# Router gate columns carried by the value and output products of a tokenizer, attention and mixture-of-experts block

## The edit

The second layer norm is linear up to a row's mean and deviation, so the gate product of h is put together from parts that other products already pass through. Gate columns are centred (their mean over the 192 rows taken away); 8 of them are put beside the value weights (4 with each half of the heads), and 8 columns Wo x Wg beside Wo. So `values` writes 388 columns where it wrote 384, and `output_product` 200 where it wrote 192; `h_all` gets 8 more columns per row. GpSimd multiplies the gate columns of the values by the first norm's deviation and adds a bias (`gate_part`), `residual` adds the output product's columns, and GpSimd multiplies by the second norm's reciprocal deviation (`logits`). The transposes of the gate's rows, the gate products and ScalarE's two copies for them go. In step 0 TensorE transposes Wo and forms Wo x Wg; in VectorE's order `gate_var(s - 2, 0)` moves from behind `keys` to ahead of `probs_turned(s - 1, 0)`. The warm-up products of the last step have other counts.

```diff
             def output_product(g):
-                    pe.matmul(PS[0:G, g, 0:D], oTh[:, g, at], woh[:, c, :], start=(c == 0), stop=False)
...
+                    pe.matmul(PS[0:G, g, 0:HW], oTh[:, g, at], woh[:, c, :], start=(c == 0), stop=False)
...
             def values(g):
...
-                    at = 2 * H * K + n * HB * V
+                    at = 2 * H * K + n * GV
...
-            def gate_rows(s):
-                for g in range(2):
-                    pe.wait_ge(s_xr[g], s + 1)
-                    for k in range(2):
-                        last = pe.transpose(PS[0:KD, 3, ...], xn2[:, g, k * KD:(k + 1) * KD], ident[0:G, 0:G])
-            def gate(s):
-                pe.wait_ge(s_xrT, s + 1)
-                for g in range(2):
-                    for k in range(2):
-                        last = pe.matmul(PS[0:G, 3, g * E:(g + 1) * E], xnT[:, k, g * G:(g + 1) * G], wg[:, k, :], ...)
+            def output_transposed():          # step 0, behind relative(1)
+                for k in range(2):
+                    for a in range(2):
+                        for c in range(3):
+                            pe.transpose(PS[:, 4 + 2 * k + a, c * 128:(c + 1) * 128],
+                                         wo[:, 3 * a + c, k * 64:k * 64 + 128], ident[:, :])
+                        last = pe.transpose(PS[:, 4 + 2 * k + a, 384:LH], boB[:, k * 64:k * 64 + 128], ident[0:G, 0:G])
+            def output_gate():                # step 0, behind values(1); content(0) waits for its copy
+                for c in range(HC + 1):
+                    pe.matmul(PS[0:n, 4, c * E:(c + 1) * E], woT[:, 0, c // 3 % 2, m], wg[:, 0, :], ...)
+                    last = pe.matmul(PS[0:n, 4, c * E:(c + 1) * E], woT[64:128, 1, c // 3 % 2, m], wg[64:128, 1, :], ...)
...
                 if not final:
                     rows_transposed(s + 1)
-                if before2:
-                    pe.wait_ge(s_v[1], s + 1)
-                    gate_rows(s - 2)
...
                     content(1)
-                if before2:
-                    gate(s - 2)
             def last_step():
-                keep_warm(8, 2)
+                pe.wait_ge(s_v[1], s + 1)
+                keep_warm(10, 2)
...
-                gate_rows(s - 1)
-                keep_warm(2, 2)
+                keep_warm(5, 2)
...
-                gate(s - 1)
-                keep_warm(3, 2)
+                keep_warm(5, 2)
...
-                keep_warm(5, 2)
-                pe.wait_ge(s_l, s)
-                gate_rows(s)
-                gate(s)
+                keep_warm(14, 2)
...
# VectorE, step
                     shifted(s - 1, 1)
+                    if not is_step(s, 1):
+                        gate_var(s - 2, 0)
                     probs_turned(s - 1, 0)
                     normalised(s - 1, 1)
                 keys(s)
-                if before2:
-                    gate_var(s - 2, 0)
                 if before_:
                     outputs_low(s - 1, 0)
# VectorE, last step
                 scores(s, 0)
                 shifted(s, 0)
                 dve.wait_ge(s_hb, s)
+                dve.wait_ge(s_gp, s)
                 residual(s - 1, 0)
+                gate_var(s - 1, 0)
+                residual(s - 1, 1)
+                gate_var(s - 1, 1)
                 scores(s, 1)
                 normalised(s, 0)
-                residual(s - 1, 1)
                 shifted(s, 1)
-                gate_var(s - 1, 0)
+                gate_input(s - 1)
                 probs_turned(s, 0)
                 normalised(s, 1)
-                gate_var(s - 1, 1)
...
# VectorE, set-up
             dve.wait_ge(s_rkp, 1)
+            gate_columns()
             v.tensor_copy(rk[:, :, :]...).then_inc(s_rk, 1)
# GpSimd
+            def gate_part(s):
+                for g in range(2):
+                    pool.wait_ge(s_v[g], s + 1)
+                for a in range(2):
+                    p_.tensor_tensor(h_all[:, bass.ds(2 * s, 2), half], v_sb[:, :, a * GV + HV:(a + 1) * GV], bc(std1...), ALU.mult)
+                pool.drain()
+                p_.tensor_tensor(hs, hs, bc(gate_bias...), ALU.add).then_inc(s_gp, 1)
             with pool.Fori(2, STEPS - 1) as s:
                 ln2_pow(s - 2)
+                logits(s - 2)
                 ln1(s + 1)
-                ln2_copy(s - 2)
+                gate_part(s)
                 bias(s + 1)
```

More of the change, by code:

```diff
@@ L51 @@
 NQKV = 2 * H * K + H * V
+HV = HB * V
+GV = HV + E // 2
+NALL = 2 * H * K + 2 * GV
+HW = D + E
+LH = 3 * 128 + G
 HIGH_BY_DVE = (1, 3)
-N_EARLY, N_CONST, N_QKV, N_AW = 5, 16, 12, 12
+N_EARLY, N_CONST, N_QKV, N_AW = 5, 16, 12, 15
 CHUNKS = NH
@@ L166, in build @@
         rrb = early("rrb", [128, HB])
-        wo = early("wo", [128, HC, D])
+        wo = early("wo", [128, HC, HW])
         boB = early("boB", [G, D])
-        wg = early("wg", [KD, 2, E])
+        wg = early("wg", [128, 3, E])
+        gate_bias = early("gate_bias", [G, E])
+        std1 = early("std1", [G, NG])
         def carve(memory):
@@ L198, in build @@
         piece = carve(wide)
+        piece(1, 2 * H * T)
+        woT = piece(128, 4 * LH).rearrange("p (k a n) -> p k a n", k=2, a=2)
+        piece = carve(wide)
         piece(1, 2 * H * (T + 2 * G + V))
         mpb = piece(G, NG * E * WAYS).rearrange("p (g e k) -> p g e k", g=NG, e=E)
-        piece(1, 3 * HB * G2 + 2 * H * V - NG * E * WAYS)
+        piece(1, 3 * HB * G2 + 4 * GV - NG * E * WAYS)
         mp = piece(G, NG * E).rearrange("p (a b) -> p a b", a=NG)
@@ L341, in build @@
         s_rk = sem("rk_ready")
-        s_xrc = [sem(f"routed_rows_copied{g}") for g in range(2)]
+        s_wot = sem("wo_transposed_and_multiplied_psum")
+        s_wotc = [sem(f"wo_transposed_copied{k}") for k in range(2)]
+        s_wg = sem("wo_gate_ready")
+        s_std = sem("ln1_std")
+        s_gp = sem("gate_part_ready")
         s_cls = sem("cls_ready")
@@ L512, in _ @@
             sp.dma_start(boB[:, :], bc(row(bo), [G, D])).then_inc(s_aw, 16)
-            sp.dma_start(wg[:, :, :], Wg.rearrange("(k p) n -> p k n", k=2)).then_inc(s_aw, 16)
+            for p0, b_, r0, rows_ in ((0, 0, 0, 128), (0, 1, 0, 64), (64, 1, 128, 64), (0, 2, 64, 128)):
+                sp.dma_start(wg[p0:p0 + rows_, b_, :], Wg[r0:r0 + rows_]).then_inc(s_aw, 16)
             sp.dma_start(tok[:, :], c_tok).then_inc(s_aw, 16)
@@ L616, in _ @@
             for p0, p1 in ((0, SPLIT), (SPLIT, G)):
-                sp.dma_start(og[p0:p1], h_all[p0:p1, 0:NG - 1]).then_inc(s_h2, 16)
+                sp.dma_start(og[p0:p1], h_all[p0:p1, 0:NG - 1, 0:D]).then_inc(s_h2, 16)
             for p0, p1 in ((0, LAST // 16 * 16), (LAST // 16 * 16, LAST)):
-                sp.dma_start(sums[(NG - 1) * G + p0:(NG - 1) * G + p1], h_all[p0:p1, NG - 1]).then_inc(s_h2, 16)
+                sp.dma_start(sums[(NG - 1) * G + p0:(NG - 1) * G + p1], h_all[p0:p1, NG - 1, 0:D]).then_inc(s_h2, 16)
             sp.wait_ge(s_tail, 1)
-            for c in s_xrc:
+            for c in s_xr:
                 sp.wait_ge(c, STEPS)
@@ L759, in values @@
                 for n in range(2):
-                    at = 2 * H * K + n * HB * V
+                    at = 2 * H * K + n * GV
                     for nth, (w, b_) in enumerate(BLOCKS):
-                        last = pe.matmul(PS[0:G, 2 * g + n, 0:HB * V], xT[:, b_, g * G:(g + 1) * G],
-                                         (wh, wl)[w][:, b_, at:at + HB * V],
+                        last = pe.matmul(PS[0:G, 2 * g + n, 0:GV], xT[:, b_, g * G:(g + 1) * G],
+                                         (wh, wl)[w][:, b_, at:at + GV],
                                          start=(nth == 0), stop=(nth == len(BLOCKS) - 1))
@@ L774, in content, with gate_mean @@
                 last.then_inc(s_sp[g], 1)
-            def gate_rows(s):
-                for g in range(2):
-                    pe.wait_ge(s_xr[g], s + 1)
-                    for k in range(2):
-                        last = pe.transpose(PS[0:KD, 3, k * G2 + g * G:k * G2 + (g + 1) * G],
-                                            xn2[:, g, k * KD:(k + 1) * KD], ident[0:G, 0:G])
-                last.then_inc(s_xrp, 1)
-            def gate(s):
-                pe.wait_ge(s_xrT, s + 1)
-                for g in range(2):
-                    for k in range(2):
-                        last = pe.matmul(PS[0:G, 3, g * E:(g + 1) * E], xnT[:, k, g * G:(g + 1) * G], wg[:, k, :],
-                                         start=(g == 0 and k == 0), stop=(k == 1), skip_group_check=True)
-                last.then_inc(s_lp, 1)
+            def gate_mean():
+                at = slice(HB * R, HB * R + E)
+                pe.matmul(PS[:, 6, at], meanw[:, :], wg[:, 0, :], start=False, stop=False, skip_group_check=True)
+                pe.matmul(PS[:, 6, at], meanw[64:128, :], wg[64:128, 1, :], start=False, stop=True,
+                          skip_group_check=True).then_inc(s_rkp, 1)
@@ new lines, in output_transposed @@
+            def output_transposed():
```

(131 more changed lines are left out.)

78 lines of the change are left out of this document (30 added, 48 removed).

## The computation

```python
h = tok(x)                                        # [64, 37, 192]
n = layernorm(h)                                  # mean and variance over the row, no scale
q, k, v = n @ Wq, n @ Wk, n @ Wv                  # 8 heads, K 64, V 96
attn = softmax((q * K**-0.5 + r_w_bias) @ k.T + relative_shift((q * K**-0.5 + r_r_bias) @ r_k.T))
h = h + (attn @ v) @ Wo + bo
x2 = layernorm(h)
logits = x2 @ Wg                                  # [tokens, 8]
topv, topi = top_k(logits, 2); w = softmax(topv)  # then priority order, capacity, experts
h = h + experts(x2, topi, w)
```

## Baseline

| | value |
|---|---|
| median time | 576.47 us |
| profiled execution, own time | 576.64 us |
| its span in the trace | 574.3 us |
| granted TensorE clock, mean | 0.964 |
| PE busy | 514.2 us (90%) |
| DVE busy | 433.9 us (76%) |
| ACT busy | 262.5 us (46%) |
| POOL busy | 220.6 us (38%) |
| steady attention step (stretch 229.2 to 251.2 us): PE, DVE, ACT, POOL busy | 21.76, 17.42, 9.78, 3.52 of 22.0 us |

### Its profile

How to read it: one execution, slowest core, us unless ns; L and a number is a source line. 1 busy time by engine, 2 the same in 40 slices (tenths; PEclk the granted TensorE clock), 3 DMA queues, 4 the chain that set the end, 5 groups by cost and what they waited for, 6 DMA issues and landing times.

```text
span 574.3 us, 13614 instructions
## 1 busy us (share of the span) xinstructions
PE 514.2 (90%) x4829; PEld 470.3 (82%) x4829; DVE 433.9 (76%) x1038; ACT 262.5 (46%) x438; POOL 220.6 (38%) x210
## 2 busy tenths in 40 slices
PE   2999788899999999999998856888999999999982
PEld 1999678889999999899896642558999999999982
DVE  7889988887787787787786576647787787886853
ACT  1222444254354354354452137238559458467450
POOL 0256630110211201202200123077878878775564
PEclk9999889999999999999999778799999999999997
DMA  8898636120220210211211059016746736547250
GB/s 199 188 204 232 165 107 163 35 53 13 48 50 5 53 44 11 54 36 18 54 33 26 1 149 250 0 52 181 163 110 131 163 79 153 124 93 157 27 173 33
DMA packets 61902, 55.02 MB, mean 96 GB/s; under 512 B 29091, under 2 KB 52451, under 8 KB 61069
## 3 DMA queue, kind: packets, MB, share of 16 engines
q1 hardware_dynamic: 52716, 45.99, 31.2%
q0 software_dynamic: 9152, 8.59, 8.7%
HBM read 39.28 MB, written 18.27 MB: 100 GB/s over the span
## 4 chain that ended last, share of the span: by engine, by line
PE 51%; DVE 16%; issue 8%; ACT 8%; SPq 6%; DMA 4%; POOL 3%; DVEq 2%; POOLq 1%; ACTq 0%
PE PS L1071 8%; PE PS L720 6%; PE PS L762 6%; PE PS L745 4%; PE PS L1069 4%; PE PS L736 3%; PE PS L753 3%; PE PS L770 3%; ACT hTh L1270 3%; PE PS L754 2%; PE PS L755 2%; DVE wide L1484 2%; DVEq L1329 2%; DVE hTl L1830 2%; ACT b2w L1276 2%
## 5 line engine op out<-in xcount | busy, mean ns | idle before, releaser
L1905 POOL TENSOR_TENSOR rs<-ve,nhalf 111x1 f32<-111x1 f32 (+2 forms) x39 | 26.5, 679 | 242.4 <-DVE ve L1504 176.3
L2051 POOL DMA_INDIRECT running_sums<-ye,gid x42 | 73.8, 1758 | 31.0 <-DVE ye L1854 22.2
L1071 PE MATMUL PS<-w2hl,hTh 128*128 128x384 f32 (+1 forms) x288 | 82.7, 357 | 0.0
L1069 PE MATMUL PS<-w2hl,hTl 128*128 128x192 f32 (+1 forms) x288 | 73.4, 255 | 3.7 <-DVE hTl L1830 3.7
L2025 POOL DMA_INDIRECT xe<-routed_rows,gid x48 | 53.3, 1110 | 38.3 <-DVE gid L1793 24.1
L1069 PEld LDWEIGHTS PS<-w2hl,hTl 128*128 128x128 f32 (+1 forms) x288 | 53.7, 186 | 6.1 <-issue 5.3
L1046 PE MATMUL PS<-xeT,w1h 128*128 128x370 f32 x252 | 56.0, 330 | 0.0
L1071 PEld LDWEIGHTS PS<-w2hl,hTh 128*128 128x128 f32 (+1 forms) x288 | 52.9, 184 | 0.5
L1830 DVE TENSOR_TENSOR hTl<-hf,hTh 128x740 fp32r<-128x740 f32 x42 | 39.0, 928 | 19.0 <-ACT hTh L1270 17.9
L720 PE MATMUL PS<-xT,wh 128*128 128x222 f32 x264 | 45.8, 283 | 1.7 <-DVE xT L1433 1.7
L1046 PEld LDWEIGHTS PS<-xeT,w1h 128*128 128x128 f32 x252 | 44.3, 188 | 0.0
(11 more groups left out here) (255 smaller groups left out, 1262.0 us busy)
## 6 DMA issues: line engine op xcount, KB each, us to landing
wide<-x SPq DMA_DIRECT2D x24, 288.0 KB, 9.5
w1r<-L_ffn_W SPq DMA_DIRECT2D x16, 384.0 KB, 4.8
rel_scores<-wide SPq DMA_DIRECT2D x66, 73.0 KB
w2r<-L_ffn_W SPq DMA_DIRECT2D x8, 576.0 KB, 4.3
w1r<-L_ffn_W SPq DMA_DIRECT2D x16, 192.0 KB, 4.4
wide<-rel_scores SPq DMA_DIRECT2D x22, 111.0 KB, 2.3
out<-running_sums SPq DMA_DIRECT2D x1, 1776.0 KB, 7.8
h_tokens<-narrow SPq DMA_DIRECT2D x24, 72.0 KB, 3.0
```

Source lines behind the costliest of these rows:

```text
L1069: pe.matmul(PS[0:n, bank, 0:D], hTl[:, c, at], w2hl[:, c, 0, :], start=(c == 0), stop=False, skip_group_check=True)
L1071: last = pe.matmul(PS[0:n, bank, 0:2 * D], hTh[:, c, at], both(w2hl[:, c, :, :]), start=False, stop=(c == HC - 1), skip_group_check=True)
L2051: p_.indirect_dma_start(sums, at, ye[0:r, e % 2, n, :], None, bounds_check=B * T + NT * 128 - 1, oob_is_err=True, compute_op=ALU.add).then ...
```

## A guess before measuring

It took the step as a loop through TensorE and VectorE, with VectorE's branch only 0.56 us short of bounding its half. Sum: 576.5 + 5 (steps) + 3.5 (set-up) - 2.5 (last step) = 582.5, stated as 582 us; range 574 to 588.

## Measured

The kernel now needs 2.5% more time.

The changed kernel takes 590.6 us (median of 4, 589.9 to 594.36), the kernel before in the same runs 577.76 us: a ratio of 1.0248, 95% interval 1.0208 to 1.0288 (the two medians divided give 1.022, inside it). It is 2.5% slower; 582 was forecast, and the range ended at 588.

The account below looks back on a forecast made before the run.

Parts of the forecast that it names:

- set-up +3.5 us: Step 0: 16 added transposes and 28 gate-size passes, 3.1 us, delay content scores; partly absorbed by waits, +3.5 us.
- nine steps +5: Loop steps: copy 0.4 us later plus 0.15 us for wider products, about 0.55 us a step, +5 us over nine.
- last step -2.5: Last step: chain loses 1.59 us of gate products and a trip, but VectorE waits for the second residual; -2.5 us.
- TensorE's saving is not on the path: Steady step: 1.26 us of gate work goes where VectorE's branch has 0.56 us slack; at most 0.56 us winnable.
- The statistics ahead of the copy cost 0.4 us a step: VectorE's order, each step: 0.98 us of statistics exceed the 0.56 us slack, so the copy starts 0.4 us later.
- The strongest way to the other side: Steps: statistics free, TensorE only bound; nine win 1.1 us each, 567.5 us; faster by over 0.5% had chance 0.17.

## Afterwards

### Why the prediction was wrong

The direction was right: forecast were 582 us and slower, measured 590.6, 2.5% slower than before (interval 2.1 to 2.9%). The time lies outside the range of 574 to 588. In the forecast's own terms, with the profiled executions beside them: set-up +3.5 us, measured +6.85 to the start of step 1's copy; nine steps +5, measured +13.54 (+3.37 in step 1, +10.17 in the eight steady ones); last step -2.5, measured -7.56; the rest 0, measured +1.07. Set-up and steps were both put too low, and the last step hid 5 us of that. A step is counted here from one VectorE copy of group 0's turned (transposed) probabilities to the next; TensorE waits for this copy once a step.

The main cause of the slowdown is the place of the group statistics in VectorE's order together with the emptied TensorE: VectorE's copy comes later, TensorE has less work and waits for it (1.85 us a step in place of 0.24), and its clock falls on coming out of the waits. With the statistics put back behind the keys' copies and all else changed, the kernel takes 579.8 us in place of 590.6, and the difference to the kernel before is within the measurement (ratio 1.0029, 0.9996 to 1.0063). Neither does it alone: the emptied TensorE with the statistics in their old place lost its clock in one of eight steady intervals, and the kernel before with nothing but the statistics moved in none of eight (580.4 us). The changed kernel lost it in five. The rest of the books is set-up and last step: +10.2 us to the second copy against -7.6 us in the last step in the profiled executions.

*TensorE's saving is not on the path.* Right. It was said that the 1.26 us of gate work a step lie where VectorE's branch of the loop ends last but for 0.56 us of slack. With the statistics put back in their old place the changed kernel has steady intervals of 21.91 us against 22.05 before: 0.14 us is what comes through.

*The statistics ahead of the copy cost 0.4 us a step.* Right in kind, half in size. With this move alone in the kernel before, the interval goes from 22.05 to 22.26 us and the kernel to 580.4 us (+0.55%). The sum counted VectorE's half of the loop that ends in the copy (8.89 to 9.31 us, +0.42) and missed that the work leaves the other half, which gets 0.2 us shorter. There VectorE has 0.98 us less to do, but waits 0.77 us for ScalarE's high parts of group 1's outputs.

*A step gets 0.55 us longer, nine steps +5 us.* This is the step that failed. The longer chain costs 0.35 us (22.4 us while the clock is full), but five of eight steady intervals took 23.5 to 24.0 us, because TensorE's granted clock fell from 1.00 to 0.50 (2.4 to 1.2 GHz) for part of each. The forecast priced every product by rows at the full clock and did not ask what the idle time would do. Before, TensorE was busy 21.8 of 22.05 us; after, 20.5 of 22.4, with waits of 0.85 and 1.00 us close together, and the clock falls on coming out of them. With four dead products of about 0.9 us put into every step from step 2 on, the clock stayed full, the eight intervals were 22.4 us (the last 21.95) and the kernel took 585.25 us. The falls cost 7.9 us in the steady intervals (186.57 against 178.70 us).

*Set-up +3.5 us.* The second term that failed, by size: it was +6.85 us to the first copy and +3.4 in step 1. The 16 transposes were priced well (1.7 us for all). A pass of the products Wo x Wg was priced at 0.11 us by the gate's own rows, with 96 rows by 111 columns stationary. It took 0.16 us with 128 by 128 at full clock (two passes in 0.32 us below), and 0.26 after the clock fell in the midst of them:

```profile
87.36 0.39 PE L813 MATMUL PS<-wg,wide 128*128 128x8 f32 x2
87.67 0.39 PE L815 MATMUL PS<-wg,wide 64*128 64x8 f32 x2
...
89.22 0.59 PE L815 MATMUL PS<-wg,wide 64*128 64x8 f32 x2
89.74 0.59 PE L813 MATMUL PS<-wg,wide 128*128 128x8 f32 x2
```

So 28 passes took from 86.12 to 91.7 us where 3.1 us were put down, and VectorE and the content scores waited for all of it. Without this product and its transposes the first copy came at 95.23 us (95.64 before the change) and the kernel took 583.4 us. The 6.85 us are no fixed size: in three other traces with the same set-up the first copy came at 101.48, 103.65 and 106.80 us, where it is 102.49 in the changed kernel's.

In step 1 the split of the wider Wo into high and low parts (1.40 us) stands ahead of group 1's outputs on VectorE. Before the change it was done in the set-up, at 83.78 us. TensorE waits 2.70 us for these outputs, where it waited 1.7 before, and its clock fell on coming out of that wait. This was read from the trace and not tried by itself:

```profile
108.82 1.40 DVE L1527 TENSOR_TENSOR wol<-wo,woh 128x1200 fp32r<-128x1200 f32 x1
...
115.39 0.34 PE L762 MATMUL PS<-woh,oTh 128*111 128x200 f32 x1 [2.70 <-DVE oTl L1501]
```

*Last step -2.5 us.* Right in sign, a third of the size in this trace: the stretch from the loop's last copy to the repeated priorities of the routing got 7.6 us shorter. Its size depends on the clock: in the run with the dead products in each step the last step's program was the same, yet the clock fell in it and the stretch was only 3.7 us shorter than before. The larger counts of warm-up products are not the reason: with the old ones the stretch was 34.4 us against 33.7. What else makes up the 7.6 us stays open.

*The strongest way to the other side,* 567.5 us if the statistics cost nothing and TensorE is the only bound, needed steps 1.1 us shorter. With the statistics in their old place they were 0.14 us shorter (21.91 us), which rules it out.

The page "TensorE: Matmul & The Clock Gate" of the Trainium skill, section "A second HAM failure mode: psum-queue depth-cycling", says of another kernel that short idles of TensorE between groups of products can be frequent enough to make its clock swing between the two levels. The traces agree: no wait of TensorE in a steady step is longer than 1.00 us, and the clock still goes from 1.00 to 0.50 and back in each of the last five.

Open stays why the first three steady intervals kept their clock with the same waits (20.57 of 22.44 us busy) and the later ones did not. The steps' own program does not settle it: with the product Wo x Wg left out of the set-up, and the same steady steps, the clock fell in seven of the eight intervals in place of five. So something other than that program has a part in it; whether it is what ran before the steady steps, when they began, or chance from one execution to the next is not shown.

### What to carry to other kernels

Before taking work off a busy TensorE, ask which engine's branch the other half of the loop runs through: if another engine ends last there, the freed time turns into waits, and the clock may take back more than was saved. Small work that fits into a wait is free only up to the length of that wait; 0.98 us put into 0.56 us costs in every round (0.4 us where it went, of which 0.2 us came back where it left). When pricing a change from rows, check at which granted clock they were taken, and whether the new waits leave that clock standing; a run with dead products in the gap separates the two cheaply.

### What the runs showed of the hardware

- The granted clock went from 1.00 to 0.50 in a step in which TensorE never waited for longer than 1.00 us at a time, and stayed at 1.00 with four dead products of about 0.9 us added to the same step.
- The same steady steps, with the same waits, lost the clock in five of eight intervals in the changed kernel and in seven of eight when only the set-up ahead of them was shorter (sums 186.57 and 189.52 us, one execution each).
- One fall cost 1.56 us in a step (23.96 against 22.40 us). In the changed kernel it came back in every later step of the loop; with the statistics put back it came once (23.19 against 21.91 us) and not again.
- fp32 products with only 8 moving columns and 128 x 128 stationary take 0.16 us a pass at full clock and 0.26 at the low one, and those with 64 rows stationary the same: 28 of them, 5.6 us.
- Runs of one program differ by up to 9 us here (577.4 to 586.4 us with clocks of 0.961 and 0.943, the changed kernel without Wo x Wg in its set-up), and the faster one has the higher mean clock.
